# Spreading a graph layer's neighbour scores with two fp32r products instead of one fp32 product

### What does this kernel compute?

```python
def _gat_heads(x, adj, W, a):           # W: [H,F,O], a: [H,2O] -> [B,H,N,O]
    O = W.shape[-1]
    Wh = jnp.einsum('bnf,hfo->bhno', x, W)
    f1 = jnp.einsum('bhno,ho->bhn', Wh, a[:, :O])
    f2 = jnp.einsum('bhno,ho->bhn', Wh, a[:, O:])
    e = f1[:, :, :, None] + f2[:, :, None, :]
    e = jnp.where(e > 0, e, LEAKY_ALPHA * e)
    e = jnp.where(adj[None, None] > 0, e, NEG_INF)
    attn = jax.nn.softmax(e, axis=-1)
    return jnp.einsum('bhnm,bhmo->bhno', attn, Wh)
...
x = _layernorm(x + _L0_gnn_ref(x, adj, ...))   # _gat_heads with 4 heads, then with 1, then a feed-forward
x = _layernorm(x + _L1_gnn_ref(x, adj, ...))   # attention with 8 heads
x = _layernorm(x + _L2_gnn_ref(x, adj, ...))   # messages summed over neighbours
x = _layernorm(x + _L3_gnn_ref(x, adj, ...))   # a last attention layer
```

### What was edited?

The neighbour scores are split in a part rounded to fp32r (`f_pair[0]`, by a ScalarE copy right behind `f_nodes`) and the remainder (`f_pair[1]`, by a GpSimd subtraction). GpSimd builds one diagonal tile of each, and TensorE multiplies `same` with both in fp32r and adds them in the bank. TensorE waits for both diagonals ahead of the mask product. Two order strings for the start of the kernel are altered by one place each.

```diff
@@ -35,9 +35,9 @@
 
 
 HEAD = {
-    "pe": "AAAAAAAAAAAAXAABABBBBABBBBAAXBABXAAAAAAAASBAACBBBCBABBCCAXBCACBBACBAAAACCAAACCAAC",
+    "pe": "AAAAAAAAAAAAXAABABBBBABBBBAAXBABXAAAAAAASBAAACBBBCBABBCCAXBCACBBACBAAAACCAAACCAAC",
     "dve": "SSAASXASAASAAAXAASAAAAABBSBABBAABBABSAASAABBAAABBABBBAAABAACBBBBBAABABACACBCCXAACBCCBAAABABABCAAABCCCACXBB",
-    "act": "ASAAXASAAXAASAAAAAAAAAASAASBABBBSBXABAABAAABBAAAAAABAAAABAAACABBBBCBAAAXBCBCAAAABBAAACAAABCCCAACCAAAACB",
+    "act": "ASAAXASAAXAASAAAAAAAAAASAASBABBBSBXABAABAAABBAAAAAABAAAABAAACABBBBCBAAAXBCBCAAAABBAAACAAABCCACACCAAAACB",
     "pool": "SAAAXXAAAAABBBAXBAAAACBAABABBCAAAXACA",
     "sp": "SSABXXSSXXSXXABXCAX",
 }
@@ -275,7 +275,8 @@
             return sb(name + "_hi", shape, F32R), sb(name + "_lo", shape, F32R)
 
         x_sw = sb("x_swapped", [P, T, D], F32)
-        dg = sb("diag", [P, T * H0, NODES], F32)
+        dg = pair("diag", [P, T * H0, NODES])
+        f_pair = pair("f_pair", [P, T * H0])
         pt0 = sb("pt0", [P, T, 2, P], F32)
         share = sb("share", [P, 2, C * H0 * G], F32R)
         zt = [share[:, s, :].rearrange("p (c h n) -> p c h n", c=C, h=H0) for s in range(2)]
@@ -358,6 +359,8 @@
         row_sum_ready = sem("row_sum_ready")
         s_sum_ready = sem("s_sum_ready")
         diag_ready = sem("diag_ready")
+        f_hi = sem("f_hi")
+        f_lo = sem("f_lo")
         exp_ready = sem("exp_ready")
         prob_ready = sem("prob_ready")
         zt_hi = sem("zt_hi")
@@ -519,10 +522,13 @@
 
                 if first:
                     pool.wait_ge(pool_set, 10)
-                RA.evacuated(pool, g, 0)
-                po.tensor_tensor(dg[:, :, :], bc(col(f_nodes[:, 1, :]), [P, T * H0, NODES]),
-                                 bc(eye2[:, :].rearrange("p (a n) -> p a n", a=1), [P, T * H0, NODES]),
-                                 ALU.mult).then_inc(diag_ready, 1)
+                pool.wait_ge(f_hi, g + 1)
+                po.tensor_tensor(f_pair[1][:, :], f_nodes[:, 1, :], f_pair[0][:, :].bitcast(F32), ALU.subtract).then_inc(f_lo, 1)
+                po.tensor_tensor(dg[0][:, :, :], bc(col(f_pair[0][:, :].bitcast(F32)), [P, T * H0, NODES]),
+                                 bc(eye2[:, :].rearrange("p (a n) -> p a n", a=1), [P, T * H0, NODES]), ALU.mult).then_inc(diag_ready, 1)
+                pool.wait_ge(f_lo, g + 1)
+                po.tensor_tensor(dg[1][:, :, :], bc(col(f_pair[1][:, :].bitcast(F32)), [P, T * H0, NODES]),
+                                 bc(eye2[:, :].rearrange("p (a n) -> p a n", a=1), [P, T * H0, NODES]), ALU.mult).then_inc(diag_ready, 1)
                 yield
                 pool.wait_ge(row_sum_ready, g + 1)
                 po.tensor_tensor(lg, lg, bc(col(rden[:, 0, :]), [P, T * H0, NODES]), ALU.mult).then_inc(prob_ready, 1)
@@ -629,8 +635,9 @@
                 RA.arrived(act, g, 0)
                 last = sc_.activation(f_nodes, RA.bank(0)[:, 0:2 * T * H0].rearrange("p (k n) -> p k n", k=2), ACT.Copy, scale=1.0 - SLOPE)
                 RA.release(last, 0)
-                yield
                 RA.evacuated(act, g, 0)
+                sc_.activation(f_pair[0][:, :], f_nodes[:, 1, :], ACT.Copy).then_inc(f_hi, 1)
+                yield
                 RA.arrived(act, g, 1)
                 for n in range(T * H0):
                     last = sc_.activation(lg[:, n, :], RA.bank(1)[:, n * NODES:(n + 1) * NODES], ACT.Relu,
@@ -1159,12 +1166,13 @@
 
                 if first:
                     pe.wait_ge(mask_set, 6)
-                pe.wait_ge(diag_ready, g + 1)
+                pe.wait_ge(diag_ready, 2 * g + 2)
                 RA.acquire(pe, g, 1)
                 te.matmul(RA.bank(1).rearrange("p (a n) -> p a n", n=NODES), ident[:, :],
                           bc(mask0[:, :].rearrange("p (a n) -> p a n", a=1), [P, T * H0, NODES]), start=True, stop=False)
-                RA.filled(te.matmul(RA.bank(1), same[:, :].bitcast(F32), dg[:, :, :].rearrange("p m n -> p (m n)"),
-                                   start=False, stop=True), 1)
+                for s in range(2):
+                    last = te.matmul(RA.bank(1), same[:, :], dg[s][:, :, :].rearrange("p m n -> p (m n)"), start=False, stop=s == 1)
+                RA.filled(last, 1)
                 yield
 
                 pe.wait_ge(prob_ready, g + 1)
```

More of the change, by code:

```diff
@@ L631, in heads @@
                 RA.release(last, 0)
+                RA.evacuated(act, g, 0)
+                sc_.activation(f_pair[0][:, :], f_nodes[:, 1, :], ACT.Copy).then_inc(f_hi, 1)
                 yield
-                RA.evacuated(act, g, 0)
                 RA.arrived(act, g, 1)
```

### What did one profiled run look like?

One profiled execution on the slowest core, in us unless ns is written; L12 is line 12 of the kernel. 1 busy time (PEld: TensorE's weight loads), 2 busy tenths in 40 slices (PEclk: granted clock), 3 DMA queues, 4 the chain that ended last, 5 costly groups with the idle time before them and its releaser, 6 DMA issues.

```text
span 1373.1 us, 39083 instructions
## 1 busy us (share of the span) xinstructions
PE 1243.5 (91%) x13632; PEld 1160.1 (84%) x13632; DVE 1113.6 (81%) x2780; ACT 884.6 (64%) x2695; POOL 559.4 (41%) x507
## 2 busy tenths in 40 slices
PE   1677999999999999999999999999999999999874
PEld 1566999998988999999889999989889999998863
DVE  4556788888888888889888888898888888897653
ACT  2435667666777676766776767667776766667431
POOL 3223444444444434444344444444444344443310
PEclk9979999999999999999999999999999999999965
DMA  6110111111111101010111110111111011100000
GB/s 197 54 32 20 37 36 33 32 40 35 34 42 42 42 27 42 31 42 27 42 42 42 31 38 31 42 31 38 42 42 42 27 36 36 42 27 21 21 13 15
DMA packets 58859, 53.01 MB, mean 39 GB/s; under 512 B 4592, under 2 KB 58416, under 8 KB 58704
## 3 DMA queue, kind: packets, MB, share of 16 engines
q1 hardware_dynamic: 58336, 51.92, 12.8%
q0 software_dynamic: 496, 0.73, 0.3%
HBM read 40.05 MB, written 8.39 MB: 35 GB/s over the span
## 4 chain that ended last, share of the span: by engine, by line
PE 72%; issue 11%; POOL 6%; DVE 5%; ACT 4%; DMA 1%; POOLq 0%; ACTq 0%; SPq 0%; DVEq 0%
PE psum L1128 18%; PE psum L1129 16%; PE psum L1130 16%; POOL hid_lo L553 3%; POOL att_lo L550 3%; PE psum L1285 2%; PE psum L1244 2%; PE psum L1364 2%; PE psum L1348 2%; PE psum L1155 2%; PE psum L1166 2%; PE psum L1335 1%; PE psum L1175 1%; ACT att_hi L708 1%; PE psum L1143 1%
## 5 line engine op out<-in xcount | busy, mean ns | idle before, releaser
L533 POOL TENSOR_TENSOR heads_lo<-work,heads_hi 128x512 fp32r<-128x512 f32 x128 | 168.1, 1324 | 199.4 <-ACT heads_hi L677 199.4
L886 DVE TENSOR_SCALAR work<-work 128x256 f32<-128x256 f32 x256 | 165.7, 697 | 7.8 <-ACT work L685 5.3
L1128 PE MATMUL psum<-share,w_heads_hi 128*128 128x256 f32 x512 | 158.3, 309 | 5.0 <-DVE work L946 2.8
L1128 PE MATMUL psum<-w_out_hi,heads_hi 128*128 128x258 f32 x512 | 150.9, 295 | 0.2 <-POOL heads_lo L533 0.2
L1129 PE MATMUL psum<-w_out_lo,heads_hi 128*128 128x258 f32 x512 | 145.5, 284 | 0.0
L1130 PE MATMUL psum<-share,w_heads_lo 128*128 128x256 f32 x512 | 145.4, 284 | 0.0
L1130 PE MATMUL psum<-w_out_hi,heads_lo 128*128 128x258 f32 x512 | 145.3, 284 | 0.0
L1129 PE MATMUL psum<-share,w_heads_hi 128*128 128x256 f32 x512 | 145.3, 284 | 0.0
L668 ACT ACTIVATE work<-psum 128x512 f32<-128x512 f32 x128 | 76.2, 596 | 77.0 <-PE psum L1130 76.8
L872 DVE BATCH_NORM_STATS2 work<-work 128x6 f32<-128x256 f32 x320 | 119.2, 414 | 4.7 <-POOL work L583 1.5
L683 ACT ACTIVATE work<-work,eps 128x2 f32<-128x2 f32 x160 | 46.4, 290 | 93.5 <-DVE work L877 93.5
(11 more groups left out here) (206 smaller groups left out, 4534.2 us busy)
## 6 DMA issues: line engine op xcount, KB each, us to landing
work<-x_dram SPq DMA_DIRECT2D x64, 256.0 KB, 2.7
work<-xT_dram SPq DMA_DIRECT2D x32, 256.0 KB, 2.6
x_swapped<-x_dram SPq DMA_DIRECT2D x64, 128.0 KB, 2.9
out_dram<-work SPq DMA_DIRECT2D x32, 256.0 KB, 2.2
qkv<-qkv SPq DMA_DIRECT2D x64, 64.0 KB, 2.0
work<-w_heads_dram SPq DMA_DIRECT2D x1, 1024.0 KB, 5.7
work<-a_heads_dram SPq DMA_DIRECT2D x1, 1024.0 KB, 8.5
qkv<-w_out_dram SPq DMA_DIRECT2D x1, 1024.0 KB, 14.9
```

Source lines behind the costliest of these rows:

```text
L533: po.tensor_tensor(ht[1][:, C * h:C * h + C, :], hf[h % 2], ht[0][:, C * h:C * h + C, :].bitcast(F32), ALU.subtract).then_inc(ht_lo, 1)
L886: add[t](ve.tensor_scalar(dst[:, t, :], src[:, t, :], mv[:, t, 0:1], rs[:, t, 0:1], ALU.subtract, ALU.mult))
L1128: te.matmul(out, lhs[0], rhs[0], start=start, stop=False)
```

### How long did it take before?

| | |
|---|---|
| median of 3 runs | 1375.7 us (1373.8 to 1378.69) |
| profiled execution | 1374.87 us, span 1373.1 us |
| PE (TensorE matmul) busy | 1243.5 us, 91% of the span |
| PEld (weight load) busy | 1160.1 us, 84% |
| DVE (VectorE) busy | 1113.6 us, 81% |
| ACT (ScalarE) busy | 884.6 us, 64% |
| POOL (GpSimd) busy | 559.4 us, 41% |
| granted TensorE clock, mean | 0.973 of full speed |

### What was expected?

TensorE's way from score matmuls to message matmul was taken as the bound. Saving 0.38 us against waiting 0.5 us gave +0.1 us in 32 groups, +3 us, at most 1 us more at the start: 1379 us, range 1371 to 1386.

### Did it help?

Slower: a run takes 0.52% more time than it did.

The changed kernel takes 1383.16 us (median of 7 runs, 1380.77 to 1386.91) where the kernel before took 1376.32 us (median of 7, 1373.8 to 1379.02) on the same chip. The ratio is 1.0052, with a 95% interval of 1.0034 to 1.0071: slower by about half a per cent. The profiled execution took 1383.16 us, with a span of 1381.3 us.

A forecast was written before the change was run, and what follows sets the result against it.

The forecast's parts named there:

- The saving: At TensorE's score products: two fp32r passes take about 0.48 us instead of 0.86 us, 0.38 us less per group.
- The wait: At the second diagonal: added ScalarE and GpSimd work against 1.06 us slack makes TensorE wait some 0.5 us per group.
- The net of the two: Saving and wait together over 32 groups: a loss of about 0.1 us per group, +3 us in all.
- Without the stall the gain would be small: At the message matmul: little gain even without a stall, as VectorE's pass ends near 731.13 and the matmul began at 731.25.
- The start: At the kernel's start, where the first group's diagonal is on the path: no more than another microsecond lost.

### Why was the prediction right in its direction and too small in its size?

**The main cause.** TensorE's saving is real and nearly all of it is lost to a wait: two fp32r score passes carry 0.46 us in the profile's chain of waits where two fp32 ones carried 0.86 us, but GpSimd's second diagonal comes so late that TensorE stands for 0.48 us in each group. Two kernels show it that have the new tiles declared behind all others, so that the old tiles keep their addresses: with TensorE's wait for the second diagonal moved behind the mask product and the first score product the kernel took 1366.69 us, with the wait as in the change 1379.25 us. What then makes the change slower by half a per cent, and not just equal, is for about half its SBUF layout: with the new tiles declared behind all others, and nothing else altered, the changed kernel took 1379.25 us in place of 1383.16 us, 3.9 of the 7 us that the change costs. The loop says it without the scatter of whole runs: one pass, which takes in one new group, takes on the mean 38.95 us before, 38.98 us with the change at the old addresses and 39.10 us with the change as it is. The 0.12 us between the last two are 3.2 us in 28 passes. What is left lies outside the loop and is told under the start.

**The saving (right).** The prediction took 0.38 us per group from the two score products. Measured: 0.40 us in the chain of waits, 0.43 us to the second message matmul, since the first matmul behind an fp32 product was followed after 0.22 us and behind an fp32r product after 0.11 us.

**The wait (right).** It reckoned a rounding copy of 0.2 us, a subtraction of 0.15 us and a second diagonal of 1.2 us against a slack of 1.06 us, and so some 0.5 us of waiting. In the changed kernel they took 0.21, 0.20 and 1.09 us, and TensorE waited for 0.48 us. That the wait is on the path was shown by a kernel which has the late diagonal and keeps the fp32 product: its loop pass took 39.49 us, 0.54 us more than before, of which the moved tiles may be some 0.1 us (an estimate: the kernel before with its tiles moved took 0.06 to 0.12 us more). With the wait moved at the old addresses the pass fell by 0.41 us, from 38.98 to 38.57 us.

**The net of the two (mis-sized, and a term left out).** The prediction put 0.1 us per group down to saving and wait, +3 us in all. At the old addresses the net was 0.03 us per pass, 0.8 us in 28 passes. The loop nevertheless lost 0.14 us per pass on the mean, because the sum had no term for the tiles that the change moves: 2 KB for the second diagonal and 64 bytes for the two small tiles, in each partition. In the kernel before, with just that space declared and never touched, undisturbed passes took 39.01 to 39.07 us, and twelve message matmuls that were 0.114 us apart were 0.120 us apart. The forecast of 1379 us comes nearest to the kernel that has the change without the moved addresses (1379.25 us), and that is luck in part: the loop of that kernel lost 0.8 us and not 3, and the rest of its loss lies outside the loop.

**"Without the stall the gain would be small" (wrong).** The prediction held that VectorE's pass, which writes the tile `xt` that the message matmul behind the score products reads, and which ended 0.12 us ahead of that matmul, would hold it back. In the changed kernel this pass ended 1.2 us ahead of it, and in the kernel with the wait moved and the old addresses kept still 0.81 us ahead. VectorE had become faster without being touched. The four scalings just ahead of that pass, in the timeline of the kernel before and in that of the changed kernel (start us, us):

```profile
726.47 4.06 DVE L886 TENSOR_SCALAR work<-work 128x256 f32<-128x256 f32 x4
```

```profile
731.41 3.09 DVE L893 TENSOR_SCALAR work<-work 128x256 f32<-128x256 f32 x4
```

On the profile pages of the two kernels one of all 256 takes 593 ns on the mean in place of 697. The kernel before with only its tiles moved still has 698 ns, and the kernel with the late diagonal and the fp32 product has 593 ns; so the added work on ScalarE and GpSimd brings it about, and neither the addresses nor the fp32r product. GpSimd now pauses for 0.4 us beside these scalings, while it waits for the rounding copy; that this pause lets VectorE through is read from the timeline and was not tried by itself. An end time was read as a bound although it could move. The 12.6 us between 1379.25 and 1366.69 us are what this step denied.

**The start (mis-sized).** Another microsecond was forecast there, for the first group's diagonal; ahead of the fourth group the profiled execution lost 3.1 us. The last score product of the first group began 1.05 us later (at 24.07 us against 23.02). The third group began 1.3 us later, and the fourth lost another 1.8 us, on a stretch that holds 3.4 us of a slower clock near 127 us. Stretches of the changed kernel, then of the kernel before (us; busy us of PE, PEld, DVE, ACT, POOL; granted clock; share and rate of the DMA):

```profile
126.60:130.00 3.40, 3.28 (x15) 3.29 (x16) 2.54 (x4) 1.03 (x1) 0.06 (x1) 0.50 0.48 152
```

```profile
126.60:130.00 3.40, 2.82 (x24) 2.61 (x22) 3.30 (x7) 1.15 (x2) 1.86 (x1) 1.00 0.04 14
```

In the changed kernel the clock was granted at half, 1.2 GHz, for these 3.4 us, and TensorE made 15 matmuls in them instead of 24. It had stood idle for 3.8 of the 14 us ahead, against 4.2 us in the kernel before; why the clock fell there is not shown. Single executions differ much here. The kernel before with only its tiles moved was at half the clock for a part of 124 to 128 us as well (0.62 on the mean there), with no instruction altered. The changed kernel with its wait moved had the full clock from 104 to 160 us, and its fourth group began 1.8 us later than in the kernel before; with the tiles behind all others and the wait as in the change the clock was at half from 120 to 128 us, and the fourth group began 6.2 us later. So what the change costs at the start is not known from one execution, and whether it brings the slower clock about stays open. The altered order of the start is hardly the reason: with the old order put back the fourth group began only 0.4 us earlier. That kernel took 1385.4 us, but two of its loop passes took 2 us more each.

### What carries over to other kernels?

A cheaper product is worth what the latest of its inputs allows: ask of each added preparation step when it ends against the moment at which the matrix engine comes to it, and put the wait in front of the instruction that needs it and not in front of the group; here moving it was worth 12.6 us with the old tiles in their old places. Declare new tiles behind the old ones, or compare with a kernel before that has the same space declared, or else a layout effect is read as an effect of the change. A neighbour's end time is no bound as long as it depends on how that neighbour meets a third engine.

### What did the runs show of the hardware that was not expected?

- Moving tiles by 2,112 bytes in each partition, with no instruction altered, changed the spacing of twelve fp32r matmuls of 256 columns (the second set of message matmuls) from 0.114 to 0.120 us. In the compared passes, two to four of each kernel, it is 0.120 us in all five kernels with moved tiles and 0.113 to 0.114 us in all three with the tiles at their old addresses. The shift slows some sets and speeds others: the twelve matmuls ahead of these went from 0.115 to 0.119 us, the second set of the feed-forward layer from 0.120 to 0.117 us, and the set behind that from 0.119 to 0.114 us. The clock was granted in full in the compared stretches. Which of the two operands, and which property of the address, is at work was not tried.
- The same shift turned 10 passes of the kernel before from 39.0 into 41.05 us. Such passes lose 2 us where a VectorE scaling of 128 columns and a GpSimd subtraction start within hundredths of a microsecond of each other: VectorE's pair takes 0.48 us when it comes first and 1.59 us when it does not, and no pass of the loop but the last one, which is longer in every kernel, took 2 us more without such a pair. The shift alone does not decide it: the changed kernel, at the same addresses, had none of these passes, and with the order of its start put back it had two. The three kernels with the tiles at their old addresses had none in their profiled executions. That short and long passes follow each other within one execution fits the scatter of the kernel with the wait moved at the shifted addresses, 1370 to 1392 us.
